# Extra TensorE products of constants around the entry of attention in a four-stage image network

**Profile.** The page is one execution under the profiler, slowest core; times in us unless marked ns, Lnnn a source line. Parts: engine busy times, 40 slices in busy tenths (PEclk is TensorE's granted clock), DMA queues, the critical chain, the costliest instruction groups (busy, mean ns, idle before and its releaser), DMA issues.

```text
span 1070.0 us, 20415 instructions
## 1 busy us (share of the span) xinstructions
PE 932.5 (87%) x7064; PEld 387.3 (36%) x7064; DVE 810.1 (76%) x2049; ACT 819.8 (77%) x1979; POOL 157.9 (15%) x296
## 2 busy tenths in 40 slices
PE   0669689998776899999889899989889899999997
PEld 0336333334332233344444333345344233334322
DVE  7457699996867999968555899968655799967544
ACT  0477799997876999987775899977776799972333
POOL 0000045221000352210000352210000122210200
PEclk9999989998898899999999899999999899999999
DMA  7996006903535069023430668113430600000600
GB/s 237 289 321 154 15 1 237 304 2 80 150 103 129 1 225 306 12 56 88 131 79 9 133 211 270 31 44 99 113 96 9 133 2 1 2 2 8 146 18 22
DMA packets 98918, 114.16 MB, mean 107 GB/s; under 512 B 8750, under 2 KB 94526, under 8 KB 98814
## 3 DMA queue, kind: packets, MB, share of 16 engines
q1 hardware_dynamic: 96352, 109.95, 36.7%
q10 hardware_dynamic: 2462, 2.89, 0.9%
HBM read 51.12 MB, written 48.11 MB: 93 GB/s over the span
## 4 chain that ended last, share of the span: by engine, by line
ACT 37%; PE 35%; issue 14%; DVE 9%; DMA 3%; SPq 1%; POOL 0%; DVEq 0%; ACTq 0%; POOLq 0%
ACT probs L772 26%; PE acc L1114 9%; PE work L945 6%; ACT rounded L749 4%; PE acc L1014 3%; PE acc L959 3%; DVE probs L1443 3%; ACT probs L756 3%; PE work L973 2%; PE work L1003 2%; PE acc L1108 2%; ACT factor L777 2%; PE acc L1130 2%; DMA front<-im2col 1%; DVE dw_y L1488 1%
## 5 line engine op out<-in xcount | busy, mean ns | idle before, releaser
L772 ACT ACTIVATE probs<-work,neg_max 128x448 f32<-128x448 f32 (+1 forms) x700 | 434.6, 648 | 10.7 <-DVE neg_max L1410 10.7
L1410 DVE TENSOR_REDUCE neg_max<-work 128x1 f32<-128x448 f32 (+1 forms) x700 | 393.3, 616 | 5.6 <-PE work L1003 5.6
L1014 PE MATMUL acc<-probs,rounded 128*64 128x448 f32 (+3 forms) x1600 | 334.2, 499 | 2.3 <-POOL rounded L700 2.2
L749 ACT ACTIVATE rounded<-work 128x784 int16<-128x784 f32 x288 | 225.9, 819 | 80.9 <-PE work L945 75.4
L1003 PE MATMUL work<-k,q 96*64 96x448 bf16 x1372 | 247.1, 379 | 23.1 <-ACT probs L772 10.7
L700 POOL TENSOR_TENSOR rounded<-v_bias,v_factor 128x256 f32<-128x256 f32 (+1 forms) x200 | 108.1, 562 | 799.4 <-DVE v_factor L1427 799.4
L945 PE MATMUL work<-front,w_lhs 96*64 96x392 bf16 x1152 | 152.9, 353 | 59.9 <-DVE probs L1443 23.5
L1394 DVE TENSOR_SCALAR rounded<-rounded 128x784 bf16<-128x784 int16 x288 | 101.9, 360 | 114.9 <-ACT rounded L749 113.6
L1003 PEld LDWEIGHTS work<-k,q 96*64 96x64 bf16 x1372 | 78.1, 108 | 284.0 <-ACT probs L772 272.5
L772 ACT ACTIVATION_READ_ACCUMULATOR probs<-work,neg_max 128x1 f32 (+1 forms) x700 | 153.9, 220 | 0.0
L1114 PE MATMUL acc<-x_hv,chosen 128*64 128x392 f32 x768 | 151.6, 494 | 0.7 <-DVE x_pad L1475 0.6
(11 more groups left out here) (220 smaller groups left out, 662.2 us busy)
## 6 DMA issues: line engine op xcount, KB each, us to landing
im2col<-parts SPq DMA_DIRECT2D x72, 609.0 KB, 7.6
front<-im2col SPq DMA_DIRECT2D x288, 152.2 KB, 2.9
x_hv<-x SPq DMA_DIRECT2D x24, 406.0 KB, 8.4
xf<-in_x SPq DMA_DIRECT2D x6, 406.0 KB, 9.9
out<-shared SPq DMA_DIRECT2D x24, 98.0 KB, 2.2
x_hv<-in_L_conv_w ACTq DMA_DIRECT2D x1, 2304.0 KB, 15.4
front<-x_pad SPq DMA_DIRECT2D x8, 203.0 KB, 4.1
front<-dw_y SPq DMA_DIRECT2D x8, 203.0 KB, 6.1
```

The source lines that it names most:

```text
L749: act.activation(rounded[:, m % RING], ring_banks(b, "main", m), ACT.Copy).then_inc(round_done, 1)
L772: act.activation(probs[0:rows, odd, u], work[0:rows, energy_bank(t % TURN, u), 0:KEYS], ACT.Exp, bias=neg_max[0:rows, odd, u:u + 1], accum ...
L1014: mm = pe.matmul(acc[C * h:C * h + C, s, 0:n], v_scaled[0:rows, odd, u, :], probs[0:rows, odd, u, at:at + n], start=(t == 0), stop=(t == N ...
L1410: dve.tensor_reduce(neg_max[0:rows, t % 2, u:u + 1], work[0:rows, energy_bank(t % TURN, u), 0:KEYS], AX.X, ALU.max, negate=True).then_inc( ...
```

**Timings so far.**

| | before |
|---|---|
| median of three runs | 1073.43 us (1071.67 to 1075.85) |
| profiled execution, own time | 1071.84 us |
| its span | 1070.0 us |
| mean granted TensorE clock | 0.969 |
| TensorE busy | 932.5 us (87%) |
| VectorE busy | 810.1 us (76%) |
| ScalarE busy | 819.8 us (77%) |
| chain that ended last, by engine | ScalarE 37%, TensorE 35%, issue 14%, VectorE 9% |

**Task.**

```python
def reference(x, ...):
    x = L0(x)   # 3x3 conv with sign weights, summed in groups of 16 of its 576 terms;
                # each partial sum is divided by 16, clipped to [-16, 15], rounded, then all are added and wrapped
    x = L1(x)   # self-attention over the 3136 pixels: q, k of 8 channels, v of 64
                #   energy = q^T k; attn = softmax(energy, axis=-1); out = v attn; gamma * out + x
    x = L2(x)   # depthwise 3x3, batch norm, relu, cut, pointwise 1x1, batch norm, relu, cut
    x = L3(x)   # 8 experts, the best 2 per image: 3x3 conv to 128, silu, 1x1 back to 64, plus a shared 1x1 and x
    return x
```

**Change tried.** A new helper issues pairs of matmuls of 448 columns on the bfloat16 weights of L0; nobody reads their output. It is called with 6 pairs at the entry of attention of images 0 and 1, with 25 pairs inside the first two tiles (14 and 11) of attention of all four images (that call has no test of b), and with 5 pairs ahead of the last k product in `image_round(-1)` and `image_round(0)`: 122 pairs, 244 matmuls in all. Nothing waits for them on another engine.

```diff
+BUSY = ((0, 6, 4, 4), (3, 3, 3, 2))
...
+            def keep_busy(n, bank):
+
+                for _ in range(n):
+                    for half in range(2):
+                        pe.matmul(acc[C * half:C * half + C, bank, 0:KEYS], w0_lhs[:, 0, 0, :],
+                                  w0_lhs[:].rearrange("r g h o -> r (g h o)")[:, 0:KEYS], start=True, stop=True)
+
             def attention(b):
+                if b < 2:
+                    keep_busy(6, CONV_BANK)
                 pe.wait_ge(qk_done, b * 8 + 7)
...
                         elif s == NSUB - 1 and t >= 1:
                             o_step(b, t - 1, 0)
+                        if t < 2:
+                            keep_busy(BUSY[t][s], CONV_BANK)
...
                     for i in QK_AT[b][m] if ahead else ():
+                        if b <= 0 and i == LAST_K:
+                            keep_busy(5, CONV_BANK + 1)
                         qk_step(b, i)
```

**Predicted.** ScalarE's exponentials pace attention. Tiles about 5.2 us, entry 0.7 to 0.9 in image 0, little in image 1: at most 6.5 us, three quarters counted, 1073.4 - 4.9 = 1068.5 us; range 1065 to 1072.5.

**Outcome.** About level: a run takes 0.44% less time than it did.

With the added products the kernel took 1069.6 us, median of 20 runs (1064.62 to 1073.58), against 1073.22 us (20 runs) before. The ratio is 0.9956, 95% interval 0.994 to 0.9973: 2.9 to 6.4 us faster. The quotient of the two medians, 0.9966, lies inside that interval. The profiled execution took 1069.34 us, with a span of 1067.6 us and a mean granted clock of 0.979 (0.969 before). TensorE issued 244 matmuls more and was busy 943.9 us instead of 932.5.

What follows compares the result with a forecast made beforehand.

Steps and rivals of the forecast that it cites:

- ScalarE paces attention: Steady attention: ScalarE sets the pace, one exponential each 0.61 us, and TensorE only has to keep up.
- the low clock makes TensorE late in the third tile: Third tile of attention: after the granted clock falls to 0.50, the added v products keep TensorE busy throughout and still late.
- work in TensorE's idle time would hold the clock: First two tiles of attention: products added where TensorE waits for ScalarE were expected to hold the clock.
- these waits: Tiles of attention: ScalarE's waits for late maxima, priced at 0.8 to 1.8 us per image, about 5.2 for four.
- two or three pairs fit between two banks: Tiles of attention: TensorE waits for ScalarE there, with room for two or three added pairs between two banks.
- some bursts would delay an energy product by a few tenths: Added products: some bursts delay an energy product by a few tenths, so three quarters of 6.5 us is counted on.
- the entry: Before attention: five pairs, at most 1.2 us, fit the 1.52 us wait before the last k product; 0.7 to 0.9 us in image 0.
- little was forecast: Entry of image 1: little gain, since the clock already begins to fall before the added products and they take twice as long.
- three quarters of 6.5 us: Whole kernel: of at most 6.5 us gain, 4.9 us is counted on because some bursts delay energy products.
- The way to slower: Second tile: clock falls anyway, 7 us where ScalarE needs 4.9, four images lose about 2 us each; 1080 us, slower 0.06.

**Why the kernel became faster by 0.44%, and where the prediction missed.**

The main cause: the products added in the first two tiles of attention keep TensorE's clock at its full level into the third tile, and ScalarE, which sets the pace there, waits less for late maxima. Before, TensorE had little to do when attention began (in image 2 it was busy 0.70 us of the 2 us from 592 us on) and its granted clock fell to 0.50 (1.2 GHz); from the third tile on, where the products with v stand between the energy products, it was then busy all the time and late. Attention from its first to its last exponential took 113.30 to 114.42 us per image before and 112.69 to 112.71 us with the change, 3.97 us less over four images. With the products in the tiles alone it took the same 112.7 us, and the time fell by the same ratio as with the whole change, 0.9956. With the same matmuls cut from 448 to 16 columns the clock fell again, attention took 113.58 to 114.52 us, and the ratio was 1.0006. This agrees with the Trainium skill, "TensorE: Matmul & The Clock Gate", Part 1 (What's actually happening): "the default state is throttled, and activity releases the throttle."

The longer the clock stays low, the more is lost. The windows from 8 to 12 us behind the first exponential, where the third tile begins, for images 0 to 3 before, and for image 2 with the change (the third number from the right is the clock):

```profile
142.76:146.76 4.00, 4.00 (x28) 1.53 (x24) 2.94 (x9) 3.20 (x12) 1.23 (x3) 0.90 0.02 4
357.32:361.32 4.00, 4.00 (x28) 1.74 (x24) 2.72 (x9) 3.17 (x11) 0.99 (x2) 0.84 0.00 0
600.28:604.28 4.00, 4.00 (x16) 1.46 (x14) 1.87 (x6) 2.55 (x10) 0.61 (x1) 0.50 1.03 213
845.48:849.48 4.00, 4.00 (x28) 1.72 (x24) 2.75 (x9) 3.17 (x11) 0.42 (x1) 0.85 1.01 211
```
```profile
600.02:604.02 4.00, 4.00 (x32) 1.62 (x28) 3.76 (x12) 3.85 (x14) 2.11 (x4) 1.00 1.04 214
```

Over the 20 attentions traced (four in each of five kernels), a clock of 1.00 in this stretch goes with 112.69 to 112.71 us (the eight with the products of 448 columns in the tiles), 0.81 to 0.90 with 113.12 to 113.71 us (eight), and 0.50 to 0.61 with 114.26 to 114.52 us (four).

The prediction, point by point:

- It said that ScalarE paces attention, that the low clock makes TensorE late in the third tile, and that work in TensorE's idle time would hold the clock. All three were shown.
- It priced these waits at 0.8 to 1.8 us an image, about 5.2 us for four. The net gain was 3.97 us in the two executions compared: 0.60, 0.85, 1.71 and 0.81 us for images 0 to 3. The waits also vary between executions, as the clock does: where they were left in place, with the entry products alone and with 16 columns, the four attentions took 3.2 and 5.5 us more than 450.80.
- It said that two or three pairs fit between two banks. By these rows two do and the third does not: four pairs took 0.92 us and one pair of energy products 0.35 us, so each further pair costs 0.57 / 3 = 0.19 us at the full clock, and an energy pair with two more makes 0.57 us, with three more 0.76 us, where the pace is 0.61. It also said that some bursts would delay an energy product by a few tenths. In every attention with the change one exponential of the second tile starts 0.81 us after the one ahead of it, where there was no late one before: 0.2 us an image, 0.8 us in all, of the size that was forecast. One in the third tile still starts 0.90 us after the one ahead (0.97 to 1.07 before); the last added product has ended by then, and what holds it is not shown. Counted by these steps, the waits before were larger than priced: 3.97 + 4 x 0.5, about 6 us, against 5.2. The Trainium skill, same page, Part 3 (Packing small matmuls — row/col tiling), tells that matmuls on different parts of the array run at the same time. The trace agrees: in the tiles the two of a pair start under 0.01 us apart, and the next pair 0.19 us later.
- The step that failed is the entry: "five pairs cost at most 1.2 us and fit into the wait of 1.52 us before the last k product", worth 0.7 to 0.9 us in image 0. That priced the pairs at the full clock, and took for granted that image 0 would have it. They took 2.08 us in image 0, where the clock had fallen ahead of them (0.50 from 122 to 128 us; they began at 124.11), and 1.75 us in image 1 (for which little was forecast), where the granted clock was 1.00 up to 340 us, when they began, and 0.57 in the four microseconds behind. The k product of image 0 began at 126.12 us though its input was complete at 125.78 (125.36 + 0.42), and it still took 1.58 us. From that input to the first energy product image 0 took 6.15 us (6.01 before) and image 1 took 5.82 us (6.02 before): 0.14 us lost and 0.20 gained. The size was right, the condition was not: where the pairs and the k products did run at the full clock, in image 0 of the kernel with the entry products alone, the same way took 5.12 us, 0.89 us less than before.
- It counted on three quarters of 6.5 us, 4.9 us, and gave 1068.5 us. The median fell by 3.6 us to 1069.6 us; the ratio stands for 4.7 us (0.0044 x 1073.2), with 2.9 to 6.4 inside its interval. That the total came out so near is luck in part: an entry gain that did not come in the execution traced, and 2 us of late exponentials, were covered by the cut of a quarter and by waits larger than priced. Its 6.5 us were not the most by its own prices either: 5.2 + 0.9 leaves 0.4 us for image 1, and four images at 1.8 us would be 7.2 us without the entry.
- The way to slower, a clock that falls although the products are there, did not occur in the tiles of any traced execution with 448 columns. It was priced with 4.9 us of ScalarE for a tile; before the change the first exponentials of the first two tiles of image 2 start 4.48 us apart (592.28 and 596.76).

The rest of the span differs between the traces for another reason. Rounds and tail took 615.23 us before, 616.80 with the change and 612.80 (1063.6 - 450.80) with the tiles' products alone, in one execution each. The round between the attentions of images 0 and 1 was 1.42 us longer with the change and as long as before (101.30 us against 101.26) without the entry products; with the entry products alone it took 103.05 us, with 16 columns 104.17. Its granted clock was 0.87 with the change, 0.87, 0.85 and 0.81 in these three, and 0.88 before. The excess with the change does not come from the added products of this round: they begin 92.9 us behind the last exponential of image 0, and ScalarE's steps lay 1.80 us behind those of before from 63 us on. In the 8 us that start 58 us behind that exponential, before and with the change:

```profile
306.06:314.06 8.00, 4.68 (x38) 2.05 (x40) 3.03 (x7) 5.54 (x8) 0.00 (x0) 1.00 0.34 95
```
```profile
304.94:312.94 8.00, 6.38 (x32) 2.49 (x34) 2.41 (x5) 4.21 (x7) 0.00 (x0) 0.57 0.31 87
```

The clock was low there in one execution and full in the other. From the added products to the next attention 0.38 us of the 1.80 came back with the change, and 0.26 us more were lost with the entry products alone.

What the entry products are worth stays open: alone they gave a ratio of 0.9978 (0.9953 to 1.0002), and no run separated the 5 pairs from the 6. None tried fewer pairs in the tiles either.

**What to carry to other kernels.**

Where an engine that is not the bottleneck idles and its clock falls, look at the next stage that needs it in full: the loss stands there, as waits of the pacing engine, and not where the idle time is. Price filler work at the low clock as well, and see whether it still fits into the idle time: five pairs that take 1.12 us at the full clock, meant for a wait of 1.52 us, took 2.08 us where the clock had fallen ahead of them, and 1.75 us where it fell as they began. The filler has to be of real width: the same 244 matmuls with 16 columns in place of 448 brought no gain (ratio 1.0006).

**What the runs showed of the hardware.**

The clock at one place of the program is not the same in each execution. In the kernel with the added matmuls cut to 16 columns, where the ten ahead of the last k product take 0.3 us, that product of image 0 ran at the full clock (0.89 us) and that of image 1 at the low one (1.58 us), after the same wait of 1.38 us. TensorE's timeline:

```profile
127.75 0.31 PE L1024 MATMUL acc<-w_lhs 96*64 96x16 bf16 x10
129.44 0.89 PE L975 MATMUL work<-x_pad,wqk 64*64 64x392 f32 x8 [1.38 <-DVE x_pad L1420]
...
345.55 0.30 PE L1024 MATMUL acc<-w_lhs 96*64 96x16 bf16 x10
347.24 1.58 PE L975 MATMUL work<-x_pad,wqk 64*64 64x392 f32 x8 [1.38 <-DVE x_pad L1420]
```

And the round between the attentions of images 2 and 3, which has no added product but the first six pairs of the next attention at its end, took 130.78 us before, 130.77 with the whole change and with the tiles' products alone, but 132.22 and 132.32 us in the executions with the entry products alone and with 16 columns, at a granted clock of 0.99 in place of 1.00. All of that arose from 8 to 12 us behind the last exponential of image 2, where the clock was 0.57 in these two and 1.00 before. The times of whole runs show it too: of the 20 runs with the change the three fastest, 1064.62 to 1065.01 us, had a mean granted clock of 0.987 to 0.990, and the three slowest, 1072.39 to 1073.58 us, one of 0.973 to 0.976. A difference of 1 to 2 us between two traces of this kernel is therefore no evidence by itself; the length of attention, which repeats within 0.02 us in all eight attentions with the tiles' products, is.
